# Scores in blocks of one batch and two heads, softmax inside the exponentials, and an fp32 expert down

**Trace summary.** The page is one execution under the profiler, slowest core; times in us unless marked ns, Lnnn a source line. Parts: engine busy times, 40 slices in busy tenths (PEclk is TensorE's granted clock), DMA queues, the critical chain, the costliest instruction groups (busy, mean ns, idle before and its releaser), DMA issues.

```text
span 307.4 us, 5718 instructions
## 1 busy us (share of the span) xinstructions
PE 265.3 (86%) x1623; PEld 219.6 (71%) x1623; DVE 216.4 (70%) x491; ACT 171.6 (56%) x560; POOL 185.4 (60%) x227
## 2 busy tenths in 40 slices
PE   7999879897898997998898896998989999999440
PEld 2757639686696886777696665887769999999420
DVE  0388977989999999896998857679554445432580
ACT  1698863786666966759292640572145556552033
POOL 8485667796868787987686647748004343442064
PEclk9999999999997999999999999899999999999855
DMA  6960303056378665644009349612243443113512
GB/s 216 393 189 3 68 1 70 0 147 168 113 196 269 179 181 147 183 142 86 1 20 252 99 123 278 215 62 86 74 129 98 132 128 117 60 68 116 193 51 85
DMA packets 60157, 39.51 MB, mean 129 GB/s; under 512 B 35952, under 2 KB 55792, under 8 KB 60128
## 3 DMA queue, kind: packets, MB, share of 16 engines
q1 hardware_dynamic: 39648, 24.02, 27.5%
q10 hardware_dynamic: 18608, 9.89, 11.2%
q0 software_dynamic: 1872, 5.25, 4.8%
HBM read 18.77 MB, written 16.18 MB: 114 GB/s over the span
## 4 chain that ended last, share of the span: by engine, by line
DVE 31%; PE 30%; POOL 17%; issue 12%; DMA 5%; ACT 3%; ACTq 0%; SPq 0%; POOLq 0%; DVEq 0%
DVE s_sb L1427 5%; POOL slots L1266 4%; PE ps_q L1064 3%; DVE m_sb L1432 3%; DVE l_sb L1442 3%; POOL s_sb L1213 2%; PE ps_q L1065 2%; PE ps_q L1066 2%; DMA yy<-picked 2%; POOL q_r L1167 2%; DVE x2p L1477 2%; DVE l_sb L1444 2%; PE ps_t L1049 2%; PE ps_t L1074 2%; DVE x2T_lo L1494 2%
## 5 line engine op out<-in xcount | busy, mean ns | idle before, releaser
L1273 POOL DMA_INDIRECT picked<-ye,xg x23 | 22.1, 962 | 41.7 <-ACT ye L675 41.4
L507 ACT ACTIVATE junk<-ps_q 128x128 f32<-128x128 f32 x128 | 33.5, 305 | 6.6 <-issue 6.6
L861 PEld LDWEIGHTS ps_s<-kT,xT_sb 128*128 128x128 f32 x256 | 33.7, 192 | 1.1
L861 PE MATMUL ps_s<-kT,xT_sb 128*128 128x128 f32 x256 | 33.7, 275 | 0.0
L1038 PE MATMUL ps_s<-sw_dn,s_sb 128*128 128x256 f32 (+1 forms) x96 | 27.5, 424 | 6.1 <-DVE s_sb L1659 5.2
L507 ACT ACTIVATION_READ_ACCUMULATOR junk<-ps_q 128x1 f32 x128 | 29.6, 236 | 0.0
L496 ACT COPY qs<-ps_q 128x512 f32<-128x512 f32 x32 | 18.7, 599 | 16.5 <-PE ps_q L738 15.1
L1167 POOL TENSOR_TENSOR q_r<-q_r,nhalf 128x8 f32<-128x8 f32 x16 | 26.6, 1663 | 1.3
L1205 POOL TENSOR_TENSOR qs<-q_a,q_b 128x512 f32<-128x512 f32 x16 | 22.4, 1398 | 7.3 <-DVE q_b L1392 7.3
L1038 PEld LDWEIGHTS ps_s<-sw_dn,s_sb 128*128 128x128 f32 (+1 forms) x96 | 18.9, 211 | 10.1 <-DVE s_sb L1659 7.4
L1219 POOL TENSOR_TENSOR s_sb<-s_sb,l_sb 128x512 f32<-128x512 f32 x16 | 18.4, 1149 | 12.1 <-DVE l_sb L1446 12.1
(11 more groups left out here) (262 smaller groups left out, 822.6 us busy)
## 6 DMA issues: line engine op xcount, KB each, us to landing
slots<-pad ACTq DMA_DIRECT2D x8, 1024.0 KB, 4.7
vg<-vg_tok SPq DMA_DIRECT2D x32, 128.0 KB, 2.5
xg<-slots SPq DMA_DIRECT2D x23, 136.0 KB, 2.1
e_raw<-wffn_in SPq DMA_DIRECT2D x18, 128.0 KB, 3.5
sw_raw<-wffn_in SPq DMA_DIRECT2D x6, 256.0 KB, 3.3
yy<-picked SPq DMA_DIRECT2D x1, 1536.0 KB, 6.8
xT_sb<-xT_in SPq DMA_DIRECT2D x2, 512.0 KB, 5.5
w_raws<-w_qup_in SPq DMA_DIRECT2D x2, 512.0 KB, 8.2
```

Source lines behind the costliest of these rows:

```text
L507: nc.scalar.activation(junk[:, c % 2], ps_q[:, h * D:(h + 1) * D], ACT.Square, accum_out=q_ss[:, u % 2, h:h + 1]).then_inc(s_q_ss, 1)
L861: i = mm(ps_s[:, h * P:(h + 1) * P], qT[:, u % 2, h * P:(h + 1) * P], kT[:, tok(u // 2)], start=False, stop=h == 4 * b + 3, skip_group_che ...
L1273: nc.gpsimd.indirect_dma_start(out=picked, out_offset=bass.IndirectOffsetOnAxis(ap=xg[:, i % XB, HID:HID + 1].bitcast(U32), axis=0), in_=y ...
```

**Starting point.**

| of the kernel before | us |
|---|---|
| busy: PE, DVE, POOL, ACT | 265.3, 216.4, 185.4, 171.6 |
| 60 to 95 us (attention): PE, DVE, ACT, POOL busy of 35 us | 30.70, 32.39, 24.59, 26.59 |
| 221 to 276 us (expert loop): PE, DVE, ACT, POOL busy of 55 us | 53.34, 26.41, 30.38, 20.20 |
| sum over the exponentials (L1442), mean of one | 0.683 |
| exponential of a unit (L539), mean of one | 0.630 |
| output copies (L1456), mean of one, four in a tile | 0.289 |
| four fp32 matmuls of the shared down (L1038) in a row | 1.03 |
| read of the first picked rows, issue to landing | 6.82 |

**Task.**

```python
# attention: 16 heads of 128, keys and values shared by the heads, causal within 64 tokens
q = rms(rope((x @ w_qc @ w_qup).reshape(b, t, 16, 128))) * q_norm_w
k = rope(rms(x @ w_k) * k_norm_w); v = x @ w_v
p = softmax(concat([mask(q @ k.T / sqrt(128)), sink]))      # sink: one logit per head
attn = p[..., :t] @ v + sparse    # sparse: rms of the compressed first 32 tokens, for tokens 32 to 63
o = einsum('btgi,gio->btgo', attn, group_w) @ final_w
x = layernorm(x + o)
x = layernorm(x + x * scan(decay, ctx * ctx))
# experts: 2 of 8 for each token, 176 wide, and a shared one 704 wide
h = silu(x @ w1_gate) * (x @ w1_up)                         # per chosen expert
y = sum(weight * (h @ w2)) + sigmoid(x @ shared_gate_w) * shared(x)
out = layernorm(x + y)
```

**Change tried.** A unit's scores are computed in blocks of one batch and two heads, 64 keys wide, so that a unit fills one bank and the two banks alternate between units. Maxima are taken from PSUM; scale, minus the maximum and the sum go into eight exponentials, one for each block. The value product goes by batch, group and head parity; the compressed part is added by VectorE where the output is copied, in place of a matmul with the `late` rows. The experts' down product takes fp32 operands unsplit, two matmuls in place of six. The picked rows are read and added, and the last norms taken, in pairs of tiles. Semaphores, buffers and the names that follow are left out of the diff.

```diff
-        vg = sb("vg", [P, 2, HALF, 2, GDIM])
+        vg = sb("vg", [P, 2, 2, 2, GROUPS, GDIM])
...
-        hT_hi = over("hT_hi", [HALF_MOE, 2, 2 * P], "z_sb", 0, F32R)
-        hT_lo = over("hT_lo", [HALF_MOE, 2, 2 * P], "x2p", 0, F32R)
+        hT = over("hT", [HALF_MOE, 2, 2 * P], "z_sb")
...
-                    load(e_raw[:, c0:c0 + HID], rows[r0:r0 + P], ld_e[e])
+                    load(e_raw[0:HALF_MOE, c0:c0 + HID], rows[r0:r0 + HALF_MOE], ld_e[e])
...
-            load(late_sb[:], late, ld["small"])
...
-                    for par in range(2):
-                        sp.dma_start(vg[par * 64:par * 64 + 64, t % 2, :, b], vg_tok[b * 64:b * 64 + 64, t % 2, par]) \
-                          .then_inc(s_vg[t % 2], 16)
+                    for pr in range(2):
+                        of_pair = vg_tok[b * 64:b * 64 + 64, t % 2].rearrange("p a (g r) o -> p r a g o", r=2)[:, pr]
+                        sp.dma_start(vg[pr * 64:pr * 64 + 64, t % 2, b], of_pair).then_inc(s_vg[t % 2], 16)
...
-            for i, (t0, t1) in enumerate(((0, 6), (6, TILES))):
-                load(yy[:, t0:t1], picked[2 * t0 * P:2 * t1 * P].rearrange("(t p r) d -> p t r d", p=P, r=2), ld_y[i])
+            for i in range(TILES // 2):
+                load(yy[:, 2 * i:2 * i + 2],
+                     picked[4 * i * P:4 * (i + 1) * P].rearrange("(t p r) d -> p t r d", p=P, r=2), ld_y[i])
...
-                    cols = slice(c * 512, (c + 1) * 512)
-                    nc.scalar.copy(qT[:, u % 2, cols], ps_t[:, cols]).then_inc(s_qT, 1)
+                    by_b = qT[:, u % 2].rearrange("p (b h s) -> p h b s", b=2, s=SEQ)
+                    nc.scalar.copy(by_b[:, 4 * c:4 * c + 4],
+                                   ps_t[:, c * 512:(c + 1) * 512].rearrange("p (h b s) -> p h b s", b=2, s=SEQ)) \
+                        .then_inc(s_qT, 1)
...
             def exp(u):
-                act.wait_ge(s_sub, 2 * (u + 1))
+                act.wait_ge(s_max, 2 * (u + 1))
+                if u >= 2:
+                    act.wait_ge(s_pT_t, u - 1)
                 nc.scalar.activation(sk_sb[:, u % 2], sk_sb[:, u % 2], ACT.Exp).then_inc(s_exp, 1)
-                nc.scalar.activation(s_sb[:, u % 2], s_sb[:, u % 2], ACT.Exp).then_inc(s_exp, 1)
+                for k in range(HALF):
+                    i = nc.scalar.activation(s_sb[:, u % 2, k],
+                                             ps_s[:, (u % 2) * CHUNK + k * SEQ:(u % 2) * CHUNK + (k + 1) * SEQ], ACT.Exp,
+                                             bias=nm_sb[:, u % 2, k:k + 1], scale=q_r[:, u % 2, k:k + 1],
+                                             accum_out=l_sb[:, u % 2, k:k + 1])
+                i.then_inc(s_exp, 1)
...
-                cols = slice(e * EW, (e + 1) * EW)
+                cols = slice(e * EW, e * EW + 2 * UP)
                 nc.scalar.copy(e_hi[:, cols], e_raw[:, cols]).then_inc(s_ehi, 1)
...
-            def high_t(i):
+            def evac_hT(i):
                 act.wait_ge(s_ht, i + 1)
-                if i == 0:
-                    act.wait_ge(s_ln2, TILES)
                 if i >= 2:
                     act.wait_ge(s_ye_mm, i - 1)
-                nc.scalar.copy(hT_hi[:, i % 2], ps_t[0:HALF_MOE, CHUNK:CHUNK + 2 * P]).then_inc(s_thi, 1)
+                nc.scalar.copy(hT[:, i % 2], ps_t[0:HALF_MOE, CHUNK:CHUNK + 2 * P]).then_inc(s_hT, 1)
...
-                if i == 4:
-                    pe.wait_ge(ld["fw"], 16)
-                    for k in range(KH):
-                        j = mm(ps_o[0:BATCH, 0:HID], sgT[:, k], fw_sb[:, k], start=k == 0, stop=k == KH - 1)
...
             def scores(u):
-                if u >= 1:
-                    pe.wait_ge(s_s1, 2 * u)
-                else:
+                t, c0 = u // 2, (u % 2) * CHUNK
+                if u >= 2:
+                    pe.wait_ge(s_exp, 2 * (u - 1))
+                if u == 0:
                     pe.wait_ge(s_kT, 1)
                     pe.wait_ge(s_k_raw, 1)
                     pe.wait_ge(s_idb, 1)
                     pe.wait_ge(ld["mask"], 16)
-                for b in range(2):
-                    mm(ps_s[:, b * 512:(b + 1) * 512], idb_sb[:], mask_sb[:], start=True, stop=False,
-                       skip_group_check=True)
-                    pe.wait_ge(s_qT, 2 * u + b + 1)
-                    for h in range(4 * b, 4 * b + 4):
-                        i = mm(ps_s[:, h * P:(h + 1) * P], qT[:, u % 2, h * P:(h + 1) * P], kT[:, tok(u // 2)],
-                               start=False, stop=h == 4 * b + 3, skip_group_check=True)
+                mm(ps_s[:, c0:c0 + CHUNK], idb_sb[:], mask_sb[:], start=True, stop=False, skip_group_check=True)
+                for pr in range(4):
+                    pe.wait_ge(s_qT, 2 * u + pr // 2 + 1)
+                    for b in range(2):
+                        k0, keys = c0 + (4 * b + pr) * SEQ, t * P + b * SEQ
+                        i = mm(ps_s[:, k0:k0 + SEQ], qT[:, u % 2, b * 512 + pr * P:b * 512 + (pr + 1) * P], kT[:, keys:keys + SEQ],
+                               start=False, stop=pr == 3 and b == 1, skip_group_check=True)
                 i.then_inc(s_s_mm, 1)
...
-                for g in range(2):
-                    for p in range(2):
-                        i = mm(ps_o[:, (2 * hf + g) * P:(2 * hf + g + 1) * P],
-                               vg[:, t % 2, 4 * hf + 2 * g + p].rearrange("p b o -> p (b o)"),
-                               pT[:, u % 2, (2 * g + p) * P:(2 * g + p + 1) * P], start=p == 0, stop=p == 1)
+                for b in range(2):
+                    for g in range(2):
+                        for hp in range(2):
+                            p0 = (2 * b + g) * P + hp * SEQ
+                            i = mm(ps_o[g * 64:g * 64 + 64, hf * P + b * SEQ:hf * P + (b + 1) * SEQ],
+                                   vg[:, t % 2, b, hp, 2 * hf + g], pT[:, u % 2, p0:p0 + SEQ],
+                                   start=hp == 0, stop=hp == 1)
...
-                pe.wait_ge(s_oT, 4 * (t + 1))
+                pe.wait_ge(s_oT, 2 * (t + 1))
+                if t == 0:
+                    pe.wait_ge(ld["fw"], 16)
                 for k in range(KH):
-                    mm(ps_o[:, 0:HID], oT[:, t % 2, k], fw_sb[:, k], start=k == 0, stop=False)
-                if t == 0:
-                    pe.wait_ge(ld["small"], 32)
-                mm(ps_o[:, 0:HID], late_sb[:, tok(t)], sgf[:], start=False, stop=True).then_inc(s_fin, 1)
...
-                    th, tl = hT_hi[:, i % 2, a * P:(a + 1) * P], hT_lo[:, i % 2, a * P:(a + 1) * P]
                     cols = bass.ds(at_w + 2 * UP + a * HID, HID)
-                    mm(dst, th, e_hi[0:HALF_MOE, cols], start=a == 0, stop=False)
-                    mm(dst, tl, e_hi[0:HALF_MOE, cols], start=False, stop=False)
-                    j = mm(dst, th, e_lo[0:HALF_MOE, cols], start=False, stop=a == 1)
+                    j = mm(dst, hT[:, i % 2, a * P:(a + 1) * P], e_raw[0:HALF_MOE, cols], start=a == 0, stop=a == 1)
...
             def r_q(u):
-                pool.wait_ge(s_q_ss, HALF * (u + 1))
-                if u >= 2:
-                    pool.wait_ge(s_s1, 2 * (u - 1))
-                power(q_r[:, u % 2], q_ss[:, u % 2], 1.0, D * RMS_EPS).then_inc(s_q_r, 1)
+                pool.wait_ge(s_q_p, u + 1)
+                nc.gpsimd.tensor_tensor(q_r[:, u % 2], q_r[:, u % 2], nhalf[:, 0:HALF], ALU.pow).then_inc(s_q_r, 1)
...
-            def sub_max(u):
-                hs = slice((u % 2) * HALF, (u % 2 + 1) * HALF)
-                pool.wait_ge(s_max, u + 1)
-                nc.gpsimd.tensor_tensor(sk_sb[:, u % 2], sink_sb[:, hs], m_sb[:, u % 2], ALU.subtract) \
-                    .then_inc(s_sub, 1)
-                nc.gpsimd.tensor_tensor(s_sb[:, u % 2], s_sb[:, u % 2],
-                                        bc(m_sb[:, u % 2].unsqueeze(2), [P, HALF, SEQ]), ALU.subtract) \
-                    .then_inc(s_sub, 1)
...
-            for t in range(TILES):
-                pool.wait_ge(s_ln3, t + 1)
-                link(nc.gpsimd.tensor_scalar(rs3[:, t:t + 1], mv3[:, t, 1:2], 1.0, LN_EPS, ALU.mult, ALU.add))
-                link(nc.gpsimd.tensor_tensor(rs3[:, t:t + 1], rs3[:, t:t + 1], nhalf[:, 0:1], ALU.pow))
-                nc.gpsimd.tensor_scalar(nb3[:, t:t + 1], mv3[:, t, 0:1], rs3[:, t:t + 1], -1.0, ALU.mult, ALU.mult) \
-                    .then_inc(s_rs3, 1)
+            for i in range(TILES // 2):
+                ts = slice(2 * i, 2 * i + 2)
+                pool.wait_ge(s_ln3, 2 * i + 2)
+                link(nc.gpsimd.tensor_scalar(rs3[:, ts], mv3[:, ts, 1], 1.0, LN_EPS, ALU.mult, ALU.add))
+                link(nc.gpsimd.tensor_tensor(rs3[:, ts], rs3[:, ts], nhalf[:, 0:2], ALU.pow))
+                for t in range(2 * i, 2 * i + 2):
+                    nc.gpsimd.tensor_scalar(nb3[:, t:t + 1], mv3[:, t, 0:1], rs3[:, t:t + 1], -1.0, ALU.mult,
+                                            ALU.mult).then_inc(s_rs3, 1)
...
-            def scale(u):
+            def sinks():
```

(160 more changed lines are left out.)

**After the run.** Run time went up by 5.8%.

The changed kernel takes 326.88 us (325.53 to 328.06), the kernel before on the same chip 308.2 us: a ratio of 1.0578, 95% interval 1.0529 to 1.0627. It is slower by 18 us where 16 less were forecast. The profiled execution took 325.53 us, its span is 323.6 us, 16.2 us more than before.

The account below looks back on a forecast made before the run. The prediction took VectorE as tightest in attention before the change and ScalarE as its limit after. From 308 us it took 6 (attention), 1 (after attention), 5 (expert loop) and 4 (end): 292 us, range 282 to 301.

Parts of the forecast that it names:

- ScalarE's new work: Attention: eight half-width exponentials at an estimated 0.21 us each, 1.7 us a unit, where one of 0.63 us stood.
- ScalarE becomes the limit, and 0.4 us a unit are still kept: Attention: ScalarE at about 8.7 us a unit limits; 0.4 us a unit kept, about 6 us, mostly first and last units.
- VectorE's gain: Attention: VectorE loses 1.4 us a unit, and 0.4 us more where four output copies become two.
- The expert loop: Down matmuls: two fp32 ones cost 0.5 us where six took 0.8; 0.25 us in each of 23 tiles, 5 us.
- The end and the stretch before the experts: End: paired norms on GpSimd and earlier adding of picked rows, 4 us; after attention: no down-weight split, 1 to 2 us.
- strongest case against: Eight exponentials land whole on ScalarE's path, 1.3 us in 16 units; the end waits elsewhere: 324 us; slower 0.05.

**Why the prediction was wrong.**

The forecast was 292 us, 16 less; the kernel takes 326.9 us, 18.7 more. **The main cause is that eight exponentials, each with a scale and a bias per partition and an accumulated sum, start 0.38 us apart on ScalarE, 3.1 us a unit where one exponential of 0.63 us stood; ScalarE becomes the limit of attention, TensorE has to wait for it, and its clock falls, which lengthens the same path again.** With constants as scale and bias, which leaves scale and maximum out of the softmax and changes nothing else, the exponentials start 0.19 us apart and the kernel takes 299.4 us, 3% faster than the one before. Attention goes in 16 units; by the starts of their first exponentials they take 156.2 us against 138.2 before, and 128.7 with the constants. Between the forecast, 16 us less, and the span, 16.2 us more, lie 32.2 us: 23.9 in the units, 5.5 at the start and 5.8 in the expert loop, less 3.0 at the end and in the stretch before the experts.

- *ScalarE's new work, put at 0.21 us an exponential, 1.7 us a unit.* This is the step that failed. The size was taken from the squares, which start 0.25 us apart and have an accumulated sum but constants as scale and bias. The runs showed 0.38 us: 0.19 for the two operands per partition, 0.1 for the accumulator (with the sums taken by VectorE they start 0.285 us apart, and the kernel takes 307.6 us), and, if these add, 0.1 for the rest. That is 1.4 us a unit that the sum lacked, 22 us in 16 units. The Trainium skill (ScalarE: Activation LUTs, "What ACT_TABLE_LOAD costs") gives 186 ns and 0.833 ns an element for an activation with constants and some 93 ns more for each per-partition operand; for 64 elements with two of them that is 425 ns by estimate. The trace agrees: one lasts 430 ns.
- *ScalarE becomes the limit, and 0.4 us a unit are still kept.* The first half was right: between 95 and 130 us ScalarE is busy 31.8 of 35 us and VectorE only 20.1 (before 25.3 and 32.6). The second half took ScalarE's own work, put at 8.7 us a unit, for the length of the unit, and so left out TensorE. In four units from 95 us on ScalarE is busy 8.8 us a unit, but the unit takes 10.2. (That 8.7 and 8.8 agree is luck: the forecast had the exponentials 1.4 us too short, but counted the DMA issues for the padding as ScalarE's time, and beside such an issue, at 106.85 us, the exponentials start at 106.69 and 107.07 us, 0.38 apart as elsewhere.)
- *TensorE's wait and its clock, put at nothing.* The query matmuls of the next unit wait for ScalarE's squares, since both use the same PSUM, and ScalarE then waits for them, 5.2 us in those four units. TensorE idles 22.3 us in front of them (before 2.8), the granted clock from 60 to 95 us is 0.80 (before 1.00), and the matmuls start 0.42 us apart in place of 0.23, the lower level, 1.2 GHz, in place of 2.4. The Trainium skill (TensorE: Matmul & The Clock Gate, Part 1) says that the throttled clock is the default and activity lifts it; the trace agrees: from 30 to 35 us, after an idle time of 4.58 us, the granted clock is 0.50, where before it was 1.00, and from 35 to 40 us, with TensorE at work again throughout, it is 0.92. What the fallen clock costs was measured with four extra matmuls in the idle time: from 95 to 130 us the clock is 1.00 and a unit takes 9.2 us, against 10.2 in the changed kernel and 8.7 in the kernel before. So 1.0 of the 1.5 us that a unit lost there is the clock, which fell because ScalarE holds TensorE up. In the whole kernel the extra matmuls gave back only 6.6 us: the first three units ran without them, and in three others, in which the squares were already done, they held the query matmuls up by 1.7 to 2.6 us.
- *VectorE's gain, put at 1.8 us a unit, of which 0.4 would be kept.* It came (42 us less busy time in the kernel) and was worth little, as VectorE was no longer the limit. With one exponential a unit again, scaling and sums on VectorE and the subtraction on GpSimd, the 16 units took 141.0 us, 15.2 less than in the changed kernel. The kernel took 314.7 us all the same, not the 302 or less expected: the late start stays, and VectorE is then full (33.0 of 35 us), also by the small copies that rearrange the query norms.
- *The start was not looked at.* VectorE's new block copies come between ScalarE's first squares and GpSimd's first power. The copies take 0.7 us, but they stand behind other work of VectorE and start at 24.7 us, where the squares were done at 18.1. GpSimd waits 6.6 us for them, to 25.5 us, and the 1,024-column low part of the group weights, behind the power in its queue, moves from 21.0 to 27.1 us. TensorE waits for that, and the first exponentials start at 38.8 in place of 33.4 us. With these two operations exchanged on GpSimd they start at 33.4 us and the kernel takes 319.3 us.
- *The expert loop, put at 5 us less.* The term was mis-sized: four rows of 1.03 us in all, called four fp32 matmuls in the table of the profile before and priced so in the forecast, are two matmuls, each of two instructions. The unsplit down takes 0.87 us a tile, the split one 0.8, and 23 tiles take 48.3 us after and 47.5 before. Nothing was won.
- *The end and the stretch before the experts, put at 4 and 1 us less.* Right: 5.4 and 2.6 us less.

The forecast's strongest case against was 324 us: the exponentials lengthen ScalarE's path by 1.3 us in each of 16 units, 21 us, nothing is won at the end, and 5 us are won elsewhere. It named the right engine, and a slower kernel was given a chance of 0.05. That it came so near in time is in part luck: it had too little for the exponentials (1.3 us where they take 2.4 more), nothing for the clock and the start, and the 5 us were won at the end and not elsewhere. The sum that the traces give is +5.5 at the start, +17.9 in the units, -2.6, +0.8 and -5.4 behind them: 16.2 us, the difference of the spans. How the 17.9 divide between the exponentials' length and the clock is shown only for the stretch from 95 to 130 us; for the first units, where the clock was lowest, it stays open, and no run had the exponentials, the clock and the start undone at once.

**What to carry to other kernels.**

Price a new instruction from a row with the same operands: a scale or bias per partition and an accumulated sum can cost more than the elements. When work moves from a full engine to a half-full one, add up the receiver's whole turn and see who waits for it: an engine that then idles may lose its clock and lengthen the same path. And where an operation gets a new input from another engine, look at what stands behind it in its queue, at the start above all.

**What the runs showed of the hardware that was not expected.**

- An exponential of 64 columns from PSUM starts every 0.19 us with an accumulated sum and constants, 0.285 us with two operands per partition and no sum, 0.38 us with both. If the two costs add, one with neither would start every 0.1 us; no run shows that.
- A matmul of fp32 operands with 256 columns shows as two instructions and takes 0.43 us; of the split operands, one takes 0.12 to 0.13. Three split matmuls, 0.4 us, are no slower than one unsplit.
- GpSimd's subtraction of 1,024 columns took 2.38 us at 21 us and 4.14 us at 27 us beside VectorE's scan; a VectorE operation on 8 columns took 1.54 us at the same time, 0.17 elsewhere. Whether the two engines hold each other up there, and by what, was not tried.
